# Outer-product network on one core: VectorE's products of two steps in one operation

### What does this kernel compute?

```python
def _L0_rec_ref(inputs, W0, b0, W1, b1, W2, b2):      # inputs: 512 x 40 x 32, LAYER_SIZES = [200, 200, 200]
    h = inputs
    outs = []
    for i, (W, bias) in enumerate(params):
        x = jnp.einsum('bhd,bmd->bhmd', h, inputs).reshape(B, -1, D)
        y = jax.nn.relu(jnp.einsum('oi,bid->bod', W, x) + bias[None, :, None])
        if i != n_layers - 1:
            h, direct = jnp.split(y, 2, axis=1)
        else:
            direct = y
        outs.append(direct)
    return jnp.concatenate(outs, axis=1).sum(-1)

z = _L0_rec_ref(e, ...)
h = jnp.concatenate([z, dense_ctx], axis=1)
h = jnp.maximum(h @ W_top1 + b_top1, 0.0)
h = jnp.maximum(h @ W_top2 + b_top2, 0.0)
y = h @ W_top3
```

### Which lines change?

A new function, `multiply_pair(s, t)`, writes the products of two neighbouring steps into two neighbouring buffers of `x` with one VectorE operation of eight tiles (seven for layer 0). It signals both steps when it ends. It waits until the low part of the step three before its first step `s` is done, which is what its second step `t` needs. In the loop and the tail it is issued at even steps, and the two low parts follow one after the other: where VectorE's order was product p, low part p - 2, product p + 1, low part p - 1, it is now products p and p + 1, low part p - 2, low part p - 1. The first twelve steps keep single products. The low parts, the other engines and all buffers are as before.

```diff
+            def multiply_pair(s, t):
+
+                room = s.at % XBUF
+                dve.wait_ge(xl_ready, t.n - (XBUF - 1))
+                if s.layer == 0:
+                    dve.wait_ge(e0_loaded[0], s.unit * 80)
+                    dve.wait_ge(e0_loaded[1], (s.unit - 1) * 48)
+                    o = x[0:K0, room:room + 2, :, :].rearrange("p b t n -> p (b t) n")[:, 0:TILES0, :]
+                    nc.vector.tensor_tensor(o, e_near_far[0:K0, 0:1, :].broadcast_to([K0, TILES0, UC]), e_near_far[0:K0, 1:1 + TILES0, :],
+                                            ALU.mult).then_inc(x_ready, 2)
+                    return
+                l = s.layer - 1
+                if s.layer == 1:
+                    for q in (s.q, t.q):
+                        dve.wait_ge(e_loaded[s.parity][q], (s.half + 1) * (16 * len(SPREAD_E)))
+                if s.first:
+                    dve.wait_ge(h_loaded[l], (s.unit + 1) * (16 * HG * len(SPREAD_H)))
+                nc.vector.tensor_tensor(x[0:K1, room:room + 2, :, :], hr[l][0:K1, 0:HG, :].unsqueeze(1).broadcast_to([K1, 2, HG, UC]),
+                                        e_rep[s.parity][0:K1, s.q:s.q + 2, :].unsqueeze(2).broadcast_to([K1, 2, HG, UC]),
+                                        ALU.mult).then_inc(x_ready, 2)
+
             def run(before, steps):
                 line = before + steps
                 for p in range(len(before), len(line)):
-                    multiply(line[p])
+                    if line[p].at % 2 == 0:
+                        multiply_pair(line[p], line[p + 1])
                     if p >= LAG:
                         low_part(line[p - LAG])
                     if p >= LAG + 3 and line[p - LAG - 3].last:
@@
             for p in range(2 * N0, len(HEAD)):
-                multiply(HEAD[p])
+                if p < BEFORE:
+                    multiply(HEAD[p])
+                elif p % 2 == 0:
+                    multiply_pair(HEAD[p], HEAD[p + 1])
                 if p >= 2 * N0 + LAG:
                     low_part(HEAD[p - LAG])
@@
             for p in range(LAST, len(TAIL)):
-                multiply(TAIL[p])
+                if TAIL[p].at % 2 == 0:
+                    multiply_pair(TAIL[p], TAIL[p + 1])
                 if p >= LAST + LAG:
                     low_part(TAIL[p - LAG])
```

### What did one profiled run look like?

The page is one execution under the profiler, slowest core; times in us unless marked ns, Lnnn a source line. Parts: engine busy times, 40 slices in busy tenths (PEclk is TensorE's granted clock), DMA queues, the critical chain, the costliest instruction groups (busy, mean ns, idle before and its releaser), DMA issues.

```text
span 2837.4 us, 64063 instructions
## 1 busy us (share of the span) xinstructions
PE 2788.4 (98%) x19048; PEld 2773.7 (98%) x19048; DVE 2727.0 (96%) x2516; ACT 1892.9 (67%) x5570; POOL 509.3 (18%) x457
## 2 busy tenths in 40 slices
PE   3999999999999999999999999999999999999999
PEld 3999999999999999999999999999999999999997
DVE  5999999999999999999999999999999999999994
ACT  3667666666667666666666676676666666676663
POOL 6876666676300000000000000000000000000000
PEclk9999999999999999999999999999999999999999
DMA  6333333333322323323322322322322223223220
GB/s 194 83 81 81 82 81 79 83 80 79 81 68 70 77 66 71 76 66 72 75 67 72 73 69 71 72 70 72 72 70 73 70 70 75 68 70 77 68 46 16
DMA packets 233706, 211.63 MB, mean 75 GB/s; under 512 B 35516, under 2 KB 230804, under 8 KB 233423
## 3 DMA queue, kind: packets, MB, share of 16 engines
q1 hardware_dynamic: 217809, 198.58, 28.8%
q0 software_dynamic: 13760, 7.81, 1.6%
q10 hardware_dynamic: 1962, 3.68, 0.4%
HBM read 140.47 MB, written 3.93 MB: 51 GB/s over the span
## 4 chain that ended last, share of the span: by engine, by line
PE 98%; DVE 1%; DMA 0%; issue 0%; ACT 0%; ACTq 0%; POOL 0%; SPq 0%; DVEq 0%; POOLq 0%
PE ps L669 59%; PE ps L676 35%; PE ps L688 3%; PE ps L717 1%; PE ps L727 0%; POOL rows L267 0%; DMA e_near_far<-scratch_e 0%; DVE x L424 0%; DMA scratch_e<-rows 0%; DVE xl L431 0%; ACTq L239 0%; DMA rows<-in_table,idx 0%; SPq L230 0%; ACT xh L516 0%; DVE yraw L438 0%
## 5 line engine op out<-in xcount | busy, mean ns | idle before, releaser
L669 PE MATMUL ps<-w,xh 125*128 125x400 f32 (+1 forms) x9088 | 1878.2, 348 | 39.0 <-ACT xh L516 38.9
L516 ACT ACTIVATE xh<-x 125x1024 fp32r<-125x1024 f32 (+2 forms) x1152 | 1207.9, 1049 | 715.7 <-PE ps L676 589.0
L669 PEld LDWEIGHTS ps<-w,xh 125*128 125x128 f32 (+1 forms) x9088 | 1582.8, 189 | 41.2 <-issue 41.1
L431 DVE TENSOR_TENSOR xl<-x,xh 125x1024 fp32r<-125x1024 f32 (+2 forms) x1152 | 1391.8, 1208 | 58.5 <-PE ps L676 49.5
L424 DVE TENSOR_TENSOR x<-hr,e_rep 125x1024 f32<-125x1024 f32 x1024 | 1249.5, 1221 | 2.5 <-DMA hr<-hr 2.5
L676 PEld LDWEIGHTS ps<-w,xl 125*128 125x128 f32 (+1 forms) x9088 | 1189.8, 191 | 2.4 <-DVE xl L431 2.2
L676 PE MATMUL ps<-w,xl 125*128 125x200 f32 (+1 forms) x9088 | 1185.4, 273 | 1.6 <-DVE xl L431 1.6
L553 ACT ACTIVATE ps<-ps,bias_sb 100x32 f32<-100x32 f32 x2032 | 504.5, 248 | 0.0
L553 ACT ACTIVATION_READ_ACCUMULATOR ps<-ps,bias_sb (+1 forms) x2032 | 401.9, 198 | 0.0
L267 POOL DMA_INDIRECT rows<-in_table,idx x160 | 280.4, 1752 | 67.7 <-issue 42.5
L533 ACT ACTIVATE yraw<-ps 128x400 f32<-128x400 f32 x192 | 97.1, 506 | 176.3 <-PE ps L676 176.3
(11 more groups left out here) (40 smaller groups left out, 64.3 us busy)
## 6 DMA issues: line engine op xcount, KB each, us to landing
e_rep<-scratch_e SPq DMA_DIRECT2D x512, 120.0 KB
e_near_far<-scratch_e SPq DMA_DIRECT2D x501, 120.0 KB
hr<-hr SPq DMA_DIRECT2D x508, 80.0 KB
hr<-hr SPq DMA_DIRECT2D x508, 45.0 KB
e_rep<-scratch_e SPq DMA_DIRECT2D x512, 5.0 KB
scratch_e<-rows POOLq DMA_DIRECT2D x217, 16.0 KB, 2.2
rows<-in_table,idx POOLq DMA_INDIRECT x160, 3.3
z<-in_w SPq DMA_DIRECT2D x4, 400.0 KB, 5.3
```

What stands on the lines that cost most here:

```text
L431: nc.vector.tensor_tensor(xl[0:s.k, s.at % LBUF, 0:s.tiles, :], x[0:s.k, s.at % XBUF, 0:s.tiles, :], xh[0:s.k, s.at % HBUF, 0:s.tiles, :]. ...
L516: nc.scalar.activation(xh[0:s.k, s.at % HBUF, 0:s.tiles, :], x[0:s.k, s.at % XBUF, 0:s.tiles, :], ACT.Copy).then_inc(xh_ready, 1)
L669: nc.tensor.matmul(ps[:, acc_bank(s.layer, c), 0:2 * MAPS], xh[0:s.k, buf_h, a, c * P:(c + 1) * P], w[s.layer][0:s.k, t, :, :].rearrange(" ...
```

### How long did it take before?

| | |
|---|---|
| median of 3 runs | 2834.91 us (2832.88 to 2837.69) |
| profiled execution: its own time / span | 2839.36 / 2837.4 us |
| TensorE matmul busy | 2788.4 us (98%) |
| VectorE busy | 2727.0 us (96%) |
| ScalarE busy | 1892.9 us (67%) |
| chain that ended last | TensorE 98%, VectorE 1% |

### What did the forecast say?

The prediction took TensorE to bound the whole loop at 42.93 us a turn; a pair's 0.09 + 0.04 - 0.09 = +0.04 us, nine times a turn +0.4, fitted VectorE's 1.3 us to spare, so 2836 us, range 2830 to 2848.

### Did it help?

Change in run time: +0.99%.

The changed kernel takes 2863.52 us (2861.37 to 2865.98, four runs) against 2834.69 us (2832.88 to 2837.69) before: a ratio of 1.0099, with a 95% interval of 1.0084 to 1.0114. It is 28.8 us slower, outside the predicted range of 2830 to 2848 us, and it went the way of the strongest rival that the prediction named (2865 us), though not by that rival's mechanism.

What follows compares the result with a forecast made beforehand.

Steps and rivals of the forecast that it cites:

- the strongest rival that the prediction named: VectorE's signal to itself costs 0.2 us, not 0.04; a turn needs 43.4 us, time about 2865 us; slower, chance 0.18.
- The frame: Whole loop: TensorE bounds, never idle, 42.93 us a turn; VectorE needs 41.6, so the change matters only if VectorE becomes slower.
- the late delivery of the first step's products: Both products of a pair arriving together costs nothing, as roundings and low parts wait for TensorE's progress and buffers stay as many.
- the sum of what a pair adds: VectorE, each pair: 0.09 lost overlap plus 0.04 signal less 0.09 saved, net +0.04 us, nine times a turn +0.4 us.
- 1.3 to spare: VectorE's operations take 38.4 + 1.7 + 1.5 = 41.6 us of TensorE's 42.93 us turn, leaving about 1.3 us waiting.
- Overlap and signal: Pair waiting for the low part just before it: lost overlap 1.22 - 1.13 = 0.09 us, plus signal estimated at 0.04 us.
- The saving: One operation's fixed part per pair: 1.13 us between starts less 1.04 for four tiles leaves 0.09 us.
- The price of the other side: Slower side, chance 0.18: VectorE signal of 0.2 us, turn 41.6 + 9 x 0.20 = 43.4 us, about 2865 us.
- a start measured on ScalarE: Signal estimate of 0.04 us: from the first product's end (2781.87) to the start of the rounding that waited for it.

### Why was the prediction wrong?

**The main cause.** VectorE, which had about 1.1 us to spare in a turn of 18 steps, lost about 1.5 us in each and became the bound: a turn grew from 42.93 to 43.33 us, and about 62 of them make 25 of the 28.8 us that the kernel lost. What took the time was not the merged product but how it is started: it waits for the VectorE operation just before it, which costs 1.1 us a turn, and two costs of that start that the prediction did not have, about 0.5 us each, used up the 0.5 us that merging saves and as much again. With one low part put between the two, pairs and all, the kernel took 2835.54 us, as before. With that wait alone put into the kernel before, and no product merged, it took 2852.89 us. With the pairs and the wait as they are, but an addition of 1 to the semaphore instead of 2, it took 2837.03 us.

**The frame was right.** The prediction had TensorE as the bound and VectorE close behind, and held that only VectorE's own length could move the end. The measured turns bear that out: the four kernels whose turn was over TensorE's 42.93 us (43.09 to 43.50) were slower than before, and the two whose turn was 42.93 or 42.91 were not. And the late delivery of the first step's products, which the prediction held to be free, was free: with single products in the pair's place the kernel was as slow (2868.31 us), and with a low part put between, ScalarE waited longer for VectorE's pairs than in the changed kernel (820.5 us against 578.5), and the time was as before (2835.54 us).

**The step that failed is the sum of what a pair adds.** The prediction wrote +0.04 us a pair: 0.09 of lost overlap and 0.04 of signal, less 0.09 saved, and so +0.4 us a turn against 1.3 to spare. The spare time was nearer 1.1: fourteen of VectorE's operations in a row took 15.89 us from start to start in the kernel before, 1.135 each and not 1.13, so 34 of them take 38.6 us and the turn 41.8. The first and the last of these starts:

```profile
1507.40 1.22 DVE L424 TENSOR_TENSOR x<-hr,e_rep 125x1024 f32<-125x1024 f32 x1
...
1523.29 1.23 DVE L424 TENSOR_TENSOR x<-hr,e_rep 125x1024 f32<-125x1024 f32 x1
```

Term by term:

- *Overlap and signal, 0.13 us predicted.* This was right. With the wait alone, a product started 1.25 us after the low part instead of 1.13, 0.12 more, nine times a turn: 1.1 us. That alone nearly used up the spare time.
- *The saving, 0.09 us predicted.* It was 0.06: a pair took 2.21 us to the next start, two products 2.27. The prediction took the fixed part from the difference of two durations rounded to 0.01 us, multiplied by four; an error of 0.01 there is 0.04 in the result. Over a turn 0.5 us.
- *The addition of 2, not in the sum.* A pair that signals two steps starts 0.10 us after the end that it waits for, and one that adds 1 starts 0.04 after it: in the trace a pair that adds 2 carries no wait of its own, and an instruction ahead of it waits in its place (see the last section). That is 0.06 x 9 = 0.5 us a turn, and it undid all that merging saved. With an addition of 1 the kernel took 2837.03 us.
- *The waits behind the wait, not in the sum.* In the loop, layer 0's pair started 0.29 us after the low part's end and layer 1's first 0.37, because the waits for their loads and a register operation stand behind that wait in program order. Before the loop, where those counts are constants, layer 0's pair starts 0.10 after it (117.95 against 117.85 in the rows below). In a turn this is about 0.5 us. With that wait moved behind the others the kernel took 2846.09 us; a turn fell by 0.24 us, not by the whole 0.46, as the gap before layer 1's pairs grew from 0.10 to 0.13 us.

So 1.1 - 0.5 + 0.5 + 0.5 is about 1.5 us before rounding (1.08 - 0.54 + 0.54 + 0.46), and less the 1.1 to spare it is the 0.4 by which a turn grew. Layer 0's pair before the loop, in the kernel after, on VectorE's timeline:

```profile
115.50 2.35 DVE L452 TENSOR_TENSOR xl<-x,xh 125x1024 fp32r<-125x1024 f32 x2
117.95 2.03 DVE L435 TENSOR_TENSOR x<-e_near_far 120x1792 f32<-120x1792 f32 x1
```

**The price of the other side came close by luck, and its chance was too low.** The prediction named as its rival a signal on VectorE itself of 0.2 us, and 2865 us for it. The signal was 0.04; that the measured time lies within 2 us of that price is luck, since other terms, which the prediction had left out, came to as much. It gave that side, which it called slower, 0.18. A net of two or three terms of 0.1 us each, times nine, against 1.3 us to spare, stood on rows rounded to 0.01 us, and on a start measured on ScalarE, not on VectorE. That bears less confidence than 0.78 for the same time.

**Any one of three repairs brings VectorE back to or near TensorE's pace.** The wait put behind the pair's other waits gave 2846.09 us, a low part between the two 2835.54, an addition of 1 2837.03. In the last two TensorE was again busy for all of the 2350 us from 250 to 2600 us, as before; so what VectorE gains below 42.93 us a turn does not show in the time, and no variant with pairs was faster than before. No run combines the repairs.

The Trainium skill's page "Perfetto Trace Analysis", in its section "Per-engine timelines", says that a VectorE operation's recorded end is the acknowledgement of its last write, and that the next operation may start reading earlier, when the execution ends. This trace agrees: neighbours that do not wait for each other overlap by 0.09 us, and a single product that waits for its neighbour starts 0.03 to 0.04 us after the recorded end. The Trainium skill's page "VectorE: DVE Perf Modes", in "The DRAIN you can't avoid", reports that a semaphore after each of eight chained tensor copies costs nothing extra. This case differs, and the measurement decides: a wait on the operation just before cost 0.12 us each time, and 17.1 us over the kernel where it was put in alone, with the waits and register work behind it.

### What carries over to other kernels?

Before merging operations on an engine with little to spare, look at what the merged one waits for: a wait for an operation with two others in between, which was free, can become a wait on the operation just before, and then the overlap, the signal and every wait and register operation written behind it are paid in full. Put such a wait last, keep one independent operation between the two, or let the merged operation add one to its semaphore; here each of the last two brought back the whole loss. And compare the spare time in a turn from start to start, not by busy shares: here VectorE's busy share fell from 96% to 94% while it became the bound.

### What did the runs show of the hardware that was not expected?

In these kernels a VectorE operation that adds 2 to a semaphore starts later after the end that it waits for than one that adds 1: 0.10 us against 0.04, for pairs of eight tiles. The traces show where this comes from. Of the 570 pairs that add 2, none carries a wait itself: the wait for the low part stands in an instruction ahead of the pair. For 192 of them that instruction does nothing else, at the line of that wait in the kernel after (DVEq is VectorE's sequencer, EVENT_SEMAPHORE an instruction that here only waits; 21 is its length in ns):

```profile
engine op xcount: duration ns min/median/max, first and last start us, forms
L430 DVEq EVENT_SEMAPHORE  x192: 21/21/21, 103.4 to 2827.5; - x192
```

For the other pairs that wait shares an instruction with the wait for a load, or is carried by a register operation. Of the 570 pairs that add 1, every one carries a wait itself, and the line of the wait for the low part has no instruction of its own in that kernel. VectorE has 1924 instructions EVENT_SEMAPHORE in the kernel after and 1391 in the one with pairs that add 1, 533 fewer; the other 390 of the 923 by which that kernel is shorter (62882 against 63805) are ScalarE's. With the pairs taken apart into single products that add 1 there are 1391 too, so that kernel, with 570 VectorE operations more, has only 37 instructions more than the change:

```profile
span 2866.9 us, 63842 instructions
```

Whether an operation that adds 2 could carry its wait no run shows. Where a pair that adds 2 had another low part between itself and the one that it waited for, the instruction ahead of it cost nothing: its wait was over about 1.06 us before the pair, which started 0.08 us before the end of its neighbour, as operations that add 1 do.
